# Flamingo block: weights 0 and 1 loaded ahead of tile 0, the token table loaded later, the late weights' loads issued ahead of the mask

**Profiler page.** The page is one execution under the profiler, slowest core; times in us unless marked ns, Lnnn a source line. Parts: engine busy times, 40 slices in busy tenths (PEclk is TensorE's granted clock), DMA queues, the critical chain, the costliest instruction groups (busy, mean ns, idle before and its releaser), DMA issues.

```text
span 484.2 us, 8207 instructions
## 1 busy us (share of the span) xinstructions
PE 435.3 (90%) x2452; PEld 232.1 (48%) x2452; DVE 425.4 (88%) x800; ACT 337.4 (70%) x695; POOL 217.5 (45%) x192
## 2 busy tenths in 40 slices
PE   3677323899999999999999999999999999999996
PEld 3256322444555555555555555555555555554442
DVE  2999989999999989999999999999999999898641
ACT  2859773767777777777777777777777777777721
POOL 6334448455555545543344444443444345453110
PEclk9775556899999999999999999999999999999999
DMA  8981772388788787777777777777777776658432
GB/s 283 410 256 42 174 211 60 109 258 220 217 217 221 210 205 212 216 206 188 208 229 203 206 207 205 203 210 209 217 207 218 200 204 210 169 158 175 108 87 88
DMA packets 98005, 94.88 MB, mean 196 GB/s; under 512 B 79356, under 2 KB 79364, under 8 KB 97988
## 3 DMA queue, kind: packets, MB, share of 16 engines
q1 hardware_dynamic: 87056, 58.73, 46.5%
q0 software_dynamic: 9792, 35.66, 22.6%
q10 hardware_dynamic: 1140, 0.28, 0.3%
HBM read 59.00 MB, written 16.78 MB: 156 GB/s over the span
## 4 chain that ended last, share of the span: by engine, by line
PE 68%; DVE 16%; DMA 6%; issue 5%; DVEq 2%; POOL 2%; ACT 1%; SPq 0%; POOLq 0%; ACTq 0%
PE psF L902 58%; PE psS L873 5%; PE psX L794 4%; DVE late L1110 2%; DVE w_rows L1022 2%; DMA wt<-qb 2%; DVE w_amax L986 2%; DMA w_rows<-in_L_ffn_weight 2%; DMA out_x<-late 2%; DVE wt L1037 1%; DVE qb L1030 1%; DVEq L1081 1%; DVE qb L1149 1%; DMA late<-w_rows 1%; PE psT L881 1%
## 5 line engine op out<-in xcount | busy, mean ns | idle before, releaser
L902 PE MATMUL psF<-wt,late 128*128 128x512 f16 x1536 | 347.4, 380 | 5.3 <-DMA late<-w_rows 2.1
L902 PEld LDWEIGHTS psF<-wt,late 128*128 128x128 f16 x1536 | 148.3, 99 | 174.7 <-issue 9.5
L491 POOL DMA_INDIRECT picked<-in_ctx,idx x64 | 90.8, 1420 | 164.5 <-issue 124.0
L660 ACT ACTIVATE ob<-psF,pow 128x512 bf16<-128x512 f32 x64 | 43.6, 685 | 55.6 <-PE psF L902 55.4
L506 POOL TENSOR_TENSOR xve<-qb,down 128x1024 f32<-128x1024 bf16 x32 | 60.6, 1894 | 46.1 <-DVE qb L1149 46.1
L569 ACT ACTIVATE xve<-xve,up 128x128 f32<-128x128 f32 x256 | 78.0, 389 | 3.0 <-DVE up L1132 2.9
L652 ACT ACTIVATE w_rows<-xve 128x1024 f16<-128x1024 f32 x32 | 33.8, 1057 | 52.3 <-POOL xve L506 52.3
L873 PE MATMUL psS<-xt,fold 128*64 128x128 f32 x512 | 39.4, 302 | 19.9 <-ACT xt L594 19.1
L873 PEld LDWEIGHTS psS<-xt,fold 128*64 128x64 f32 x512 | 30.9, 150 | 32.6 <-ACT xt L594 20.5
L1110 DVE SCALAR_TENSOR_TENSOR late<-picked,prob,xs 128x1024 f32<-128x1024 f32 x32 | 42.6, 1331 | 4.2 <-DMA out_x<-late 4.2
L794 PE MATMUL psX<-ident,xs 128*128 128x128 f32 x256 | 37.7, 296 | 9.0 <-ACT xt L594 4.6
(11 more groups left out here) (84 smaller groups left out, 363.0 us busy)
## 6 DMA issues: line engine op xcount, KB each, us to landing
xs<-in_x SPq DMA_DIRECT2D x32, 512.0 KB, 3.4
out_x<-late SPq DMA_DIRECT2D x31, 512.0 KB, 3.8
late<-in_L_xattn_W_q SPq DMA_DIRECT2D x4, 1024.0 KB, 14.3
w_rows<-in_L_ffn_weight SPq DMA_DIRECT2D x4, 512.0 KB, 7.8
w_rows<-in_L_ffn_weight POOLq DMA_DIRECT2D x4, 512.0 KB, 9.9
picked<-in_ctx,idx POOLq DMA_INDIRECT x64, 5.7
late<-w_rows SPq DMA_TRANSPOSE x64, 3.0
out_x<-late SPq DMA_DIRECT2D x2, 256.0 KB, 2.0
```

Source lines behind the costliest of these rows:

```text
L491: pool.indirect_dma_start(picked[:, r, j, :], None, ctx_sets.rearrange("b n d -> (b n) d"), bass.IndirectOffsetOnAxis(idx8[:, r, j:j + 1], 0),
L660: act.activation(ob[:, r, h * HALF:(h + 1) * HALF], psF[h][:], ACT.Copy, scale=pow2[:, h:h + 1]).then_inc(ob_done, 1)
L902: mm = pe.matmul(psF[h][:], part[:, r, k, :], wt[:, w, k, h * HALF:(h + 1) * HALF], start=(i == 0), stop=(i == STEPS - 1))
```

**Starting point.**

| what | us |
|---|---|
| median of 3 runs | 487.02 (485.94 to 487.79) |
| the profiled execution | 486.05, span 484.2 |
| TensorE matmuls busy | 435.3 (90%) |
| VectorE busy | 425.4 (88%) |
| ScalarE busy | 337.4 (70%) |
| GpSimd busy | 217.5 (45%) |

**Computes.**

```python
# x: (4, 1024, 1024) f32; ctx_2048: (4, 64, 1024); itok: (1024, 4) int32, values 0 to 63
def xattn(t, sets, router, W_q, b_q, itok):
    q = jnp.einsum('bsd,ed->bse', t, W_q) + b_q
    scores = jnp.einsum('bse,ne->bsn', q, router) / math.sqrt(1024)
    mask = (itok[:, :, None] == jnp.arange(64)[None, None, :]).any(axis=1)
    scores = jnp.where(mask[None], scores, -inf)
    # all but the two largest scores of a token are dropped
    return jnp.einsum('bsn,bnd->bsd', softmax(top2(scores)), sets)

def ffn(t, weight):            # q: values rounded to fp8 by scales of blocks
    xd = dequant(quant_per_token(t, 128))        # 1 x 128 blocks
    wd = dequant(quant_per_block(weight, 128))   # 128 x 128 blocks, (1024, 1024)
    return (xd @ wd.T).astype(bfloat16)

x = x + tanh(g_xattn) * xattn(layernorm(x), ctx_2048, router, W_q, b_q, itok)
x = x + tanh(g_ffn) * ffn(layernorm(x), weight)
```

**Modification.** SyncE issues the loads of weight blocks 0 and 1 ahead of that of tile 0. ScalarE issues the token table's load behind its copies of tile 0 and the router, and not as its first step. GpSimd waits for the first part of W_q, issues the loads of weight blocks 4 to 7, and then makes the mask.

```diff
@@ sync
-            load_x(first(0))
             load_w(0)
             load_w(1)
+            load_x(first(0))
             load_w(2)
             load_wq(0)
             load_w(3)
@@ gpsimd
             pool.tensor_tensor(pair[:], ident[:, 0:N], ident[:, N:P], ALU.add).then_inc(pair_done, 1)
 
+            pool.wait_ge(ld_wq[0], 16)
+            load_late()
             mask()
-            load_late()
             rstd_x(first(0))
@@ scalar
-            act.dma_start(tok_i[:], itok.rearrange("(s p) j -> p s j", p=P)).then_inc(ld_tok, 16)
             act.dma_start(r_rows[:], router).then_inc(ld_router, 16)
             ...
             x_cols(first(0))
             router_cols()
+            act.dma_start(tok_i[:], itok.rearrange("(s p) j -> p s j", p=P)).then_inc(ld_tok, 16)
             w_scale_up(0)
```

**Forecast.** VectorE's fixed order was taken to bound the kernel at the start. Its mask pass moving 6.3 us, plus 1.2 for busy DMA engines, minus 1.0 given back, made 6.5: 487.0 + 6.5 = 493.5 us, range 490 to 499.

**After the run.** Run time went up by 3.1%.

The changed kernel takes 502.2 us (501.36 to 502.97) against 487.02 before: a ratio of 1.0313, 95% interval 1.0285 to 1.0341, about 15 us slower. The profiled execution has a span of 501.2 us against 484.2.

What follows compares the result with a forecast made beforehand.

Steps and rivals of the forecast that it cites:

- the table's landing: The token table, issued after ScalarE's copy at 12.7 us, lands at 17.0, with the same 4.3 us as before.
- the surcharge: Extra landing time for the table while W_q and late weights fill the DMA engines: 1 to 3 us, 1.2 summed.
- The moment of issue: Tile 0 lands at 9.1 us, TensorE turns it and the router until 12.1, ScalarE's copy ends and the table issues at 12.7.
- the mask held: GpSimd's mask is ready 8.78 us after the table lands, at 25.8; VectorE's pass moves from 19.48, by 6.3 us.
- the give-back: VectorE's little idle time behind its pass over the mask recovers 1 us of the delay.
- Early weights give nothing: Maxima of weights 0 and 1 start some 2 us earlier; not kept, as TensorE turns tile 0 and the router first.
- GpSimd's earlier issue of the late weights: Loads issued ahead of the mask gain nothing, since VectorE reads weight 4 only behind the mask.

**Why the prediction was wrong.**

The main cause: the token table, issued into full DMA queues, lands 15.4 us after its issue where it took 4.3, the mask is ready at 35.3 us, and VectorE, which needs it in the middle of its fixed order, stands still for 16.2 us. With the table's load put back as ScalarE's first step and the rest of the change kept, the kernel took 491.8 us against 502.2, and the table landed in 4.2 us. With the load left late and the same 16 KB read as 128 packets in place of 1,024, it landed in 6.3 us and the kernel took 494.5 us.

The forecast was slower, 493.5 us with a range of 490 to 499. The direction and the path (a late table, a late mask, VectorE's pass over it) were right, the size was not.

- **The step that failed: the table's landing.** I took the 4.3 us that it needed at the start, and for busy DMA engines 1.2 us more in the sum, where I had said 1 to 3. It took 15.4 us, 11.1 more than at the start. I read that the DMA engines would be full, but no row stood behind the size of the surcharge.

  Some 3.5 us passed before the table's first packet. Then it took turns: from 19 to 21 us the queues of GpSimd, SyncE and ScalarE moved 103, 102 and 102 packets, so each 16 B packet of the table paid for two of about 4 KB. By those counts, shared evenly over 16 engines, an engine's turn of three queues took about 2 x 16 / 102 = 0.31 us, and 64 such turns would be an estimated 20 us. The packets took 12 us, because GpSimd's packets began only after 16 us, SyncE's loads ran out at about 24 and GpSimd's at about 25.6; 383 of the 1,040 packets passed after 25 us. So the landing was set by the turns and, at the end, by when the other queues ran dry. As 128 packets the table was through by 17.4 us, with both queues still full, so it was the count of packets that kept it there so long.

  The Trainium skill's "DMA: Bandwidth & Descriptors", section "Queues, rings and completion order", says that each DMA engine goes round its queues packet by packet. The equal counts agree. The same section gives some 9 to 17 descriptors as typical for a packet; here each of the table's 1,024 runs of 16 B was counted as a packet by itself.
- **The moment of issue: 1.6 us too late.** I had tile 0 land at 9.1 us and the table issued at 12.7, after ScalarE's copy. Tile 0 was there at 8.1, and the issue stands at 11.14, 0.01 us after that copy's start at 11.13: the queue did not wait for the copy to end. Most of the difference is the table itself, gone from the start: with its load first again, TensorE started on tile 0 at 9.32 us.
- **The rest of the sum: the mask held, the give-back is unclear.** The mask takes 8.8 us again (26.58 to 35.34). With the two corrections the pass should move by 6.3 - 1.6 + 11.1 = 15.8 us, and it moved by 15.9. I gave 1 us back by VectorE's later gaps. The layer's first matmuls moved by 16.4 us; the twelve matmuls behind them took 1.85 us more, at a granted TensorE clock of 0.59 in place of 1.00, which was not in the sum; the profiled spans are 17.0 us apart and the medians 15.2. So about 1 us came back behind those matmuls, but no row shows that it came from VectorE's gaps.
- **Early weights give nothing: right.** Their maxima started 2.5 and 2.2 us earlier, but TensorE turned tile 0 and the router first and came to them at 11.03 us, where it had been 10.36. Alone, this reordering of the loads took 487.5 us against 487.1, no difference.
- **GpSimd's earlier issue of the late weights "is worth nothing": wrong, it costs.** With it undone in the changed kernel the time was 499.0 us, 3.2 less, and the table landed in 10.2 us: these loads are a second queue of large packets that the table takes turns with, and 2.10 MB more before the queues run out. And with the table first, the wait for W_q and the issues still held the mask's start to 15.71 us, where it had been 5.07. That kernel took 491.8 us, and with GpSimd's part undone as well, so that only weights 0 and 1 stood ahead of tile 0, 487.5: this part cost 4.3 us there.

What a part costs depends on which others are in, because the mask waits for the later of two things, the table and GpSimd's turn: GpSimd's part cost 4.3 us with the table early, by its own turn, and 3.2 with it late, when the table is much the later, by way of the table's landing.

**What to carry to other kernels.**

A small load that feeds a long chain belongs ahead of the bulk loads, or should be laid out so that it is few and long runs: in these runs with full DMA engines each of its packets, however small, waited for about one large packet of every other busy queue, until those queues ran out. What it costs is not read from its bytes. Before moving a step to "where there is time", find the first engine that needs its result and the place in that engine's fixed order; here one VectorE instruction of 0.4 us stopped everything behind it. An earlier start on one engine is a gain only if the engine that uses it has nothing else first.

**What the runs showed of the hardware.**

The same load of 16 KB in 16 B runs took 4.2 to 15.4 us, depending on what was queued beside it, and its packets, which went through in 2.1 us at the start (818 of 1,040 of them in 0.6 us), took 12 us among full queues (14.5 to 26.5 us in the changed kernel).

GpSimd and VectorE can hold each other up. In the changed kernel with the table's load put back as ScalarE's first step, the mask ran beside VectorE's weight passes, and two neighbouring steps came out long; its timeline:

```profile
18.28 1.27 POOL L468 TENSOR_TENSOR miss<-miss,diff 128x512 f32<-128x512 f32 x1
18.57 2.06 DVE L1023 SCALAR_TENSOR_TENSOR w_rows<-w_abs,w_rows 128x1024 f32<-128x1024 f32 x1
...
19.63 1.92 POOL L466 TENSOR_TENSOR diff<-set_no,tok_f 128x512 f32<-128x512 f32 x1
```

VectorE's pass takes 1.21 us elsewhere and GpSimd's subtraction 1.06; here each is some 0.85 us longer, and each ends about one microsecond after the other engine's step did (20.63 against 19.55, 21.55 against 20.63). With the table read as 128 packets, GpSimd's cast of the table took 1.18 us in place of 0.21 and ended at 18.63 us, 0.07 after such a pass of VectorE (17.35 to 18.56). The Trainium skill's "SBUF — State Buffer", section "Who interferes with whom", says that a VectorE instruction with two SBUF inputs contends with a GpSimd instruction that reads SBUF. These rows agree.
